# One bank per gate for both directions, and 64x64 products for the shifted state, in a recurrent stage

### Which function is being tuned?

```python
def step(carry, x_t):
    h_prev, c = carry
    h_next = jnp.concatenate([h_prev[1:], jnp.zeros((1, COUT), x_t.dtype)], axis=0)
    s2s = h_prev @ k0.T + h_next @ k1.T + b_s2s
    gates = (x_t + s2s) @ w_ih.T + bias
    i, f, g, o = jnp.split(gates, 4, axis=-1)
    c = jax.nn.sigmoid(f) * c + jax.nn.sigmoid(i) * jnp.tanh(g)
    h_new = jax.nn.sigmoid(o) * jnp.tanh(c)
    return ((h_new, c), h_new)
...
left = _diag_lstm(x, *params)
right = jnp.flip(_diag_lstm(jnp.flip(x, 3), *params), 3)
```

### What was edited?

Each bank now holds one gate with both directions (direction 0 on partitions 0 to 63, direction 1 on 64 to 127). The products over x and h keep 128 rows of the array and use 64 of its columns, one per direction. The shifted products contract over 64 rows and write 64 partitions: one of a pair of gates (`kept`) reads the state from the tile `h`, the other (`turned`) from the half of the tile with x in which the state now stands the other way round. One activation of 128 partitions serves a gate. The order of gates on ScalarE is i, g, f, o (0, 2, 1, 3), and VectorE waits for f before the product with c, and for o before h.

```diff
--- before.py
+++ after.py
@@ -1053,14 +1053,15 @@
         HALF = COLS // 2
         KT = COLS // P
         assert COLS % P == 0
-        PAIRS = ((2, 0), (1, 3))
+        PAIRS = ((0, 2), (1, 3))
+        ORDER = (0, 2, 1, 3)
         ROW = (slice(0, C), slice(C, P))
         WI = sb("w_i2s", [C, C]); IM = sb("i2s_mask", [C, C]); WT = sb("w_ihT", [C, 4 * C])
         WTD = sb("w_ihT_twice", [C, 4, P]); KK = sb("k01", [C, 2, C]); L = sb("lhs", [C, 3, 2, C])
         BI = sb("b_in", [C, 2]); BS = sb("b_sum", [C, 1]); BG = sb("b_gates", [P, 2, 4]); GBIAS = sb("gate_bias", [P, 4])
-        A = sb("gate_weights", [P, 2, 2, 2, P])
+        A = sb("gate_weights", [P, 2, 4, 2, C])
         R = sb("x_and_h", [P, 2, 2, COLS + 1])
-        HB = sb("h", [P, 2, COLS])
+        HB = sb("h", [P, 2, COLS + 1])
         CT = sb("c", [P, COLS])
         GS = sb("gates", [P, 2, 4, HALF])
         TC = sb("tanh_c", [P, 2, HALF])
@@ -1089,7 +1090,7 @@
 
             def load(u, b):
                 for d in (0, 1):
-                    sp.dma_start(R[ROW[1 - d], b, d, 0:COLS], xs[bass.ds(2 * u + b, 1), ROW[d]]
+                    sp.dma_start(R[ROW[d], b, d, 0:COLS], xs[bass.ds(2 * u + b, 1), ROW[d]]
                                  .rearrange("t p a r -> (t p) (a r)")).then_inc(x_loaded[b], 16)
 
             def store(u, b):
@@ -1143,13 +1144,24 @@
                         lo = half * HALF
                         n = 0 if half else 1
                         pe.wait_ge(h_ready, t * 2 + 1 + n)
-                        for q in range(4):
-                            p, d = q // 2, q % 2
-                            pe.wait_ge(gate_ready, t * 8 + n * 4 + q + 1)
-                            o = PS[:, q, 0:HALF]
-                            pe.matmul(o, A[:, d, p, 0, :], R[:, b, d, lo:lo + HALF], start=True, stop=False)
-                            pe.matmul(o, A[:, d, p, 1, :], R[:, b, d, lo + 1:lo + 1 + HALF], start=False, stop=True)\
-                                .then_inc(gate_mm, 1)
+                        for p in (0, 1):
+                            for e in (0, 1):
+                                g = PAIRS[p][e]
+                                pe.wait_ge(gate_ready, t * 8 + n * 4 + 2 * p + e + 1)
+                                for d in (0, 1):
+                                    pe.matmul(PS[ROW[d], g, 0:HALF], A[:, d, g, 0, :], R[:, b, d, lo:lo + HALF],
+                                              start=True, stop=False, skip_group_check=True)
+                            wait_apart(pe, h_kept, t * 2 + 1 + n)
+                            kept, turned = PAIRS[p]
+                            for d in (0, 1):
+                                mm = pe.matmul(PS[ROW[d], kept, 0:HALF], A[ROW[d], d, kept, 1, :],
+                                               HB[ROW[d], b, lo + 1:lo + 1 + HALF], start=False, stop=True,
+                                               skip_group_check=True)
+                                mt = pe.matmul(PS[ROW[d], turned, 0:HALF], A[ROW[1 - d], d, turned, 1, :],
+                                               R[ROW[1 - d], b, d, lo + 1:lo + 1 + HALF], start=False, stop=True,
+                                               skip_group_check=True)
+                            mm.then_inc(gate_mm, 1)
+                            mt.then_inc(gate_mm, 1)
 
                     pe.wait_ge(h_kept, t * 2 + 2)
                     pe.wait_ge(hT_ready, t + 1)
@@ -1167,13 +1179,10 @@
                     for n, half in enumerate((1, 0)):
                         lo = half * HALF
                         act.wait_ge(h_kept, t * 2 + n + 1)
-                        for q in range(4):
-                            p, d = q // 2, q % 2
-                            act.wait_ge(gate_mm, t * 8 + n * 4 + q + 1)
-                            for g, r in zip(PAIRS[p], (ROW[d], ROW[1 - d])):
-                                ins = act.activation(GS[ROW[d], half, g, :], PS[r, q, 0:HALF],
-                                                     ACT.Tanh if g == 2 else ACT.Sigmoid, bias=GBIAS[r, g:g + 1])
-                            ins.then_inc(gate_ready, 1)
+                        for q, g in enumerate(ORDER):
+                            act.wait_ge(gate_mm, t * 8 + n * 4 + 2 * (q // 2) + 2)
+                            act.activation(GS[:, half, g, :], PS[:, g, 0:HALF], ACT.Tanh if g == 2 else ACT.Sigmoid,
+                                           bias=GBIAS[:, g:g + 1]).then_inc(gate_ready, 1)
                         act.wait_ge(c_ready, t * 2 + n + 1)
                         act.activation(TC[:, half, :], CT[:, lo:lo + HALF], ACT.Tanh).then_inc(tanh_ready, 1)
                     act.wait_ge(hT_mm, t + 2)
@@ -1198,12 +1207,11 @@
                 v.tensor_copy(WTD[:, :, a * C:(a + 1) * C], WT[:, :].rearrange("o (g c) -> o g c", g=4)).then_inc(prep, 1)
             v.wait_ge(prep_mm, 1)
             for d in (0, 1):
-                for p in (0, 1):
-                    for g, m in zip(PAIRS[p], (ROW[d], ROW[1 - d])):
-                        gate = slice(g * C, (g + 1) * C)
-                        v.tensor_copy(A[ROW[1 - d], d, p, 0, m], PS[ROW[1 - d], 0, gate])
-                        v.tensor_copy(A[ROW[d], d, p, 0, m], PS[ROW[d], 1, gate])
-                        ins = v.tensor_copy(A[ROW[d], d, p, 1, m], PS[ROW[d], 2, gate])
+                for g in range(4):
+                    gate = slice(g * C, (g + 1) * C)
+                    v.tensor_copy(A[ROW[d], d, g, 0, :], PS[ROW[d], 0, gate])
+                    v.tensor_copy(A[ROW[1 - d], d, g, 0, :], PS[ROW[1 - d], 1, gate])
+                    ins = v.tensor_copy(A[:, d, g, 1, :], PS[:, 2, gate])
             ins.then_inc(prep, 1)
             v.wait_ge(prep, 6)
             v.tensor_tensor(GBIAS[:, :], GBIAS[:, :], PS[:, 3, 0:4], ALU.add).then_inc(prep, 1)
@@ -1216,13 +1224,14 @@
                         G = GS[:, half]
                         v.wait_ge(gate_ready, t * 8 + n * 4 + 2 + 4)
                         v.tensor_tensor(G[:, 2, :], G[:, 2, :], G[:, 0, :], ALU.mult).then_inc(own_dve, 1)
-                        v.wait_ge(gate_ready, t * 8 + n * 4 + 4 + 4)
+                        v.wait_ge(gate_ready, t * 8 + n * 4 + 3 + 4)
                         v.tensor_tensor(c, c, G[:, 1, :], ALU.mult).then_inc(own_dve, 1)
                         v.wait_ge(own_dve, (t * 2 + n) * 2 + 2)
                         v.tensor_tensor(c, c, G[:, 2, :], ALU.add).then_inc(c_ready, 1)
+                        v.wait_ge(gate_ready, t * 8 + n * 4 + 4 + 4)
                         v.wait_ge(tanh_ready, t * 2 + n + 1)
                         for d in (0, 1):
-                            ins = v.tensor_tensor(R[ROW[d], 1 - b, d, lo:lo + HALF], TC[ROW[d], half, :],
+                            ins = v.tensor_tensor(R[ROW[1 - d], 1 - b, d, lo:lo + HALF], TC[ROW[d], half, :],
                                                   G[ROW[d], 3, :], ALU.mult)
                         ins.then_inc(h_ready, 1)
                         v.wait_ge(hT_mm, t + 1)
```

### What does the profiler show before the change?

One profiled execution on the slowest core, in us unless ns is written; L12 is line 12 of the kernel. 1 busy time (PEld: TensorE's weight loads), 2 busy tenths in 40 slices (PEclk: granted clock), 3 DMA queues, 4 the chain that ended last, 5 costly groups with the idle time before them and its releaser, 6 DMA issues. The chain is left out here.

```text
span 13331.4 us, 107699 instructions
## 1 busy us (share of the span) xinstructions
PE 7735.8 (58%) x26294; PEld 3103.5 (23%) x26294; DVE 6170.2 (46%) x8183; ACT 5428.5 (41%) x8343; POOL 7503.1 (56%) x7857
## 2 busy tenths in 40 slices
PE   7887878788787878433888883332332332332332
PEld 2222222222222222111444441111111111111111
DVE  2445454444545454453444444454545454545444
ACT  6655646565565556312888882111111111111100
POOL 0375757576675757573000002777777777777776
PEclk9888889888888888666999996665665665665665
DMA  0233333233333323475222226343434343433332
GB/s 8 66 99 92 98 92 98 91 97 94 96 98 92 98 90 99 121 177 135 55 58 55 58 58 120 100 121 101 121 101 121 101 121 100 121 101 102 101 95 90
DMA packets 1169070, 1280.20 MB, mean 96 GB/s; under 512 B 795966, under 2 KB 924414, under 8 KB 1164670
## 3 DMA queue, kind: packets, MB, share of 16 engines
q0 software_dynamic: 338688, 925.30, 23.4%
q1 hardware_dynamic: 815710, 347.84, 11.3%
q10 hardware_dynamic: 14368, 3.21, 0.1%
HBM read 1080.00 MB, written 195.82 MB: 96 GB/s over the span
## 5 line engine op out<-in xcount | busy, mean ns | idle before, releaser
L420 POOL DMA_INDIRECT d_gathered<-table,d_iu x3528 | 3736.7, 1059 | 1305.8 <-issue 969.7
L420 POOL DMA_INDIRECT b_gathered<-table,b_iu x3528 | 3654.7, 1036 | 1306.0 <-issue 973.7
L538 PE MATMUL PS<-ident,d_sample 128*128 128x128 f32 (+1 forms) x1960 | 497.8, 416 | 3129.2 <-DVE d_sample L895 2980.8
L883 DVE TENSOR_TENSOR b_gathered<-b_gathered,PS 128x2304 f32<-128x2304 f32 x392 | 1000.9, 2553 | 1658.5 <-DMA b_gathered<-table,b_iu 1648.6
L883 DVE TENSOR_TENSOR d_gathered<-d_gathered,PS 128x2304 f32<-128x2304 f32 x392 | 1001.0, 2554 | 1623.5 <-DMA d_gathered<-table,d_iu 1613.3
L516 PE MATMUL PS<-b_key 64*128 64x448 f32 (+1 forms) x5600 | 1566.6, 641 | 8.5 <-ACT b_values L684 6.0
L699 ACT ACTIVATE d_sampleT<-PS 128x512 f32<-128x512 f32 x392 | 233.1, 595 | 3242.2 <-PE PS L538 3242.2
L690 ACT ACTIVATE b_weights<-PS 128x896 f32<-128x896 f32 (+1 forms) x1400 | 1269.4, 907 | 666.1 <-PE PS L516 664.9
L526 PE MATMUL PS<-b_weights,b_values 128*64 128x448 f32 (+1 forms) x5600 | 1448.4, 602 | 8.3 <-ACT b_weights L693 8.2
L693 ACT ACTIVATE b_weights<-b_weights 128x896 f32<-128x896 f32 (+1 forms) x1400 | 1330.3, 950 | 44.6
L1174 ACT ACTIVATE l_gates<-PS,l_gate_bias 64x448 f32<-64x448 f32 x1792 | 1125.6, 628 | 32.0 <-PE PS L1151 2.8
(11 more groups left out here) (222 smaller groups left out, 9618.9 us busy)
## 6 DMA issues: line engine op xcount, KB each, us to landing
b_gathered<-table,b_iu POOLq DMA_INDIRECT x3528
d_gathered<-table,d_iu POOLq DMA_INDIRECT x3528, 2.7
l_x_and_h<-xs SPq DMA_DIRECT2D x224, 224.0 KB, 3.6
hs<-l_hT SPq DMA_DIRECT2D x224, 224.0 KB, 2.4
d_h<-hs SPq DMA_DIRECT2D x32, 1554.0 KB, 27.9
table<-b_table_rows SPq DMA_DIRECT2D x208, 128.0 KB, 1.9
table<-d_table_rows SPq DMA_DIRECT2D x208, 128.0 KB, 2.4
xs<-b_key SPq DMA_DIRECT2D x14, 1568.0 KB, 18.0
```

The costliest lines, as they stand in the source:

```text
L420: pool.indirect_dma_start(GB[:, g, k, :], None, tables[b], bass.IndirectOffsetOnAxis(ap=ix, axis=0)).then_inc(gathered[g], 16)
L538: mm = pe.transpose(PS[0:n, 5 + 2 * (s // 4), (s % 4) * P:(s % 4 + 1) * P], S[:, t % 2, s * P:s * P + n], K.ident[:, :])
L883: v.tensor_tensor(g4, g4, w4, ALU.mult).then_inc(weighed, 1)
```

### What were the times without the change?

| | us |
|---|---|
| time before, median of 3 runs | 13325.44 (13321.46 to 13329.72) |
| the profiled execution: its time; its span | 13333.26; 13331.4 |
| first and last start of the stage's products (L1151's weight loads start at 6276.4) | 6277.2 and 8082.3 |
| 7100 to 7700, inside the stage: PE busy, DVE busy, ACT busy | 525.84, 277.98, 488.74 of 600 |
| granted TensorE clock in that stretch, as a share of full speed | 0.93 |
| ScalarE's two copies of the transposed state (L1183), together | 0.96 |
| TensorE's seven transposes (L1157), first start to last end | 0.93 |

### What happened to the run time?

Run time went down by 4.2%.

| | us |
|---|---|
| time before, median of 8 runs | 13325.53 (13314.48 to 13331.72) |
| time after, median of 8 runs | 12764.16 (12752.85 to 12774.88) |
| after / before | 0.9579, 95% interval 0.9568 to 0.9589 |
| span of the profiled execution, before and after | 13331.4 and 12777.3 |

The change made the kernel 561 us faster. Where the time went is seen in two views. The first is the sum of one line's instructions, of the kernel after: the products over x and h (L1152), and the activations that take the gates out (L1184). Behind x stands the number of instructions, then the shortest, median and longest of one in ns, then the first and last start in us.

A forecast was written before the change was run, and what follows sets the result against it. TensorE was to replace ScalarE as the limit: 4.5 us per half, 9.0 + 1.05 for transposes, about 10.1 per step, 11.4 with shape changes; 112 x 4.7 = 526 us gained, so 12800 us, range 12640 to 13010.

The forecast's parts named there:

- quarters of the array overlap as halves of it do: TensorE's shifted products: two slots per half beside four for x, 4.5 us per half, if quarters overlap.
- The way to slower: Shifted products' quarters do not overlap: 6.0 us per half, step 19, kernel near 13650; chance of slower 0.09.
- The step was forecast at 11.4 us: One step of the stage: floor about 10.1 us on TensorE, taken as 11.4 with losses at changes of shape.
- eight changes of the products' shape: TensorE's products alternate between shapes: 0.1 to 0.2 us lost for each of some eight changes per step.
- the transposes: TensorE's transposes in each step of the stage: 1.05 us, added to 9.0 for the products.
- the forecast one (526): Gain expected in the stage: 112 steps x 4.7 us = 526 us.
- The guess that sigmoid first saves a load: ScalarE, per two steps: with sigmoid first, one table load of the pair, 1.28 us each, was expected to go.

### Why was the prediction right?

The prediction gave 12800 us, and 12764.16 was measured. Its direction, mechanism and size held.

**ScalarE set the pace before.** The prediction added up ScalarE's work in order: per half of a step 5.15 us for eight activations, 1.35 of waiting for c and 0.58 for tanh(c), four times per pass of two steps, with two copies and two table loads: 32.8 us against 32.2 measured. That reading holds; a part of the 0.6 too much is that the instruction behind a tanh(c) starts 0.48 us after it, 0.10 before it ends. In the whole stage ScalarE's activations of the gates waited 2.8 us for TensorE and tanh(c) 302.6 us for c. With the two gates of the first bank swapped, so that a sigmoid comes first, the kernel before had one table load less per pass and took 13261.51 us instead of 13333.27: 72 us less, within the noise the length of the loads. And with the new work on TensorE, but two activations per gate and c waiting for the last gate, the kernel took 13293.3: TensorE's two slots less per half (a slot is the 0.75 us from one product of 448 columns to the next) were worth nothing while ScalarE's long chain stood.

This is the main cause of the gain: **ScalarE's chain per half fell from 7.08 to about 3.9 us (2.47 for four gates + 0.83 of waiting for c + 0.58 for tanh(c)). An activation of 128 partitions costs what one of 64 costs, 0.63 us, and one bank per gate lets one activation do the work of two; and VectorE starts on c when f is out and no longer waits for o.** With this relief and the shifted products still on all 128 rows, the kernel took 12991.05, 342 us less than before (13333.27 beside it); 72 of these belong to the table load. Putting the second activation back into the changed kernel brought it from 12764.16 to 13017.55, and the late wait for c on top of it to 13293.3. So the early start on c is worth as much as the halved activations, 276 us against 253 (279 against 231 in the stages of the traces), but only while a gate takes two activations. One activation per gate with the late wait was not run. An estimate from the rows, 4 x (2.47 + 1.35 + 0.58) + 2 x 0.96 + 1.28 = 20.8 us of ScalarE per pass against 22.4 of TensorE, says that the halved activations would have been enough by themselves; that is not shown.

**TensorE became the limit, at six slots.** The prediction took it that quarters of the array overlap as halves of it do. They do: four 64x64 products start within 0.02 us of each other and take one slot together. In the stage TensorE is busy for 600 of 600 us, where it was for 523. With the shifted products back on all rows, eight slots per half instead of six, the kernel took 12991.05, so the quarters are worth 227 us more (214 in the stage of the traces), and only because ScalarE had got out of the way. The way to slower, quarters one after the other, did not come.

| median, us (stage in the trace) | 8 slots per half | 6 slots per half (quarters) |
|---|---|---|
| ScalarE's long chain, one table load per pass | 13261.51 (1735) | 13293.3 (1762) |
| ScalarE's short chain | 12991.05 (1466) | 12764.16 (1252) |

**The size.** The step was forecast at 11.4 us and is 11.18: four pairs of gates of 2.57 and 0.91 for the seven transposes. The slots came out at 0.75 as assumed. The mis-sized terms are small: 1.35 us per step was allowed for eight changes of the products' shape, and they cost 0.15 to 0.16 each, about 1.3; the transposes were put at 1.05 and take 0.91. These 0.91 hold a ninth change, which the prediction's "some eight" left out: in the kernel before, where the shape stays, the next product starts 0.76 after the first transpose (8004.52 to 8005.28). The 0.22 us less make 112 x 0.22 = 25 us of the 27 by which the stage's gain (553) exceeds the forecast one (526). The medians give 561, because the two profiled executions took 13333.26 and 12779.21, 8 and 15 us above them.

That the price belongs to the change of shape and not to the quarters was shown by reordering the products, all products over x and h of a half first and then the quarters, four changes less per step: 12712.37 us. A price of this size could have been read in the kernel before: in the attention stage, where products on row halves and on column halves alternate, a pair starts 0.95 and 0.91 us after the one ahead of it (2004.02, 2004.97, 2005.88), 0.20 and 0.16 more than a slot, with TensorE busy throughout and at full clock. That fits the price; no run tests that stage.

The Trainium skill, page "TensorEngine Tiling (Array Packing)", section "Tiling Modes" (Key Properties), states that changing the tiling mode drains TensorE, while different tiles of one mode work in parallel. The traces agree, and put a price on it: 0.15 to 0.16 us per change, and nothing between the products over x and h and the shifted ones when both use the same shape.

**The table load.** The guess that sigmoid first saves a load held: 56 loads instead of 112. The Trainium skill, page "ScalarE: Activation LUTs", section "Table sets: the hidden batching unit", lists tanh both in the set of exp and in that of sigmoid, and sigmoid in one. That would explain why a tanh at the head of a pass is followed by a second load for sigmoid, while a sigmoid at the head serves both; the names of the sets are not in the trace. The same page of the Trainium skill, section "What ACT_TABLE_LOAD costs", puts a switch to another set at about 2.66 us, a load of 1.283 and a drain of 1.38. The load is 1283 ns here too, but no drain of that size shows. In the kernel before, the first gate's activation ends at 7315.32, the second load starts at 7315.32 and the next activation at 7316.62, 1.30 after it; and a load taken away was worth 1.28. The one load per pass that is left no longer sets the pace in the changed kernel.

**The clock.** TensorE's granted clock, 0.92 in the mean before and 1.00 after (6600 to 7200), follows the gaps and does not explain the gain. Before, TensorE waited 4.08 us behind the table loads and then ran at the lower level (0.50 granted from 7317.3 to 7321), one product per 1.5 us instead of 0.75, but it caught up while ScalarE worked off its chain: ScalarE hardly waited for it, as said, and with one load less per pass the kernel before gained just the load.

### What carries over to other kernels?

When an engine works strictly in order, add up its chain with its waits and compare with the period. Here ScalarE was busy for 82% of the time and waited for c for nearly all the rest, and it was the limit; TensorE, busy for 87%, was not. Lay out a matmul's result so that one elementwise instruction covers all 128 partitions, since 64 cost as much here (629 and 631 ns on ScalarE, 621 and 625 on VectorE, for 448 columns). Let each wait in such a chain be for what is needed next and not for the last of the group: starting on c before o was out took up to 276 us off. Splitting the array into quarters pays once TensorE is the limit, and products of one shape should then be grouped, as a change of shape cost 0.15 to 0.16 us.

### What was not expected of the hardware?

- With two activations per gate and the late wait for c in the changed kernel, the next instruction of ScalarE starts 0.60 us after a tanh(c) started, and 0.48 us after in the kernel before with sigmoid first (7008.19 after 7007.71). Four of these per pass make 4 x 0.12 x 56 = 27 us. That is the difference of the two stages in the traces (1762 and 1735), and most of the 32 us between 13293.3 and 13261.51. Why was not found.
- Four activations of 128x448 that all have their data take 2.21 us (0.55 each) in the kernel with the reordered products, also right behind a table load (7009.59), and 2.47 in the changed kernel, right behind one too. Why was not found either.
